# A transformer layer on one core: weight splits moved into the projection stage, and a norm chain cut into fused pieces

### What does this kernel compute?

```python
def _tc_rmsnorm(x, t, gw, gb, bw, bb):
    g = (t @ gw.T + gb)[:, None, :]
    b = (t @ bw.T + bb)[:, None, :]
    inv_rms = jax.lax.rsqrt(jnp.mean(x * x, axis=-1, keepdims=True) + EPS)
    return g * x * inv_rms + b
...
    attn = jnp.einsum('blhd,bmhd->bhlm', q, k) / scale
    p = jax.nn.softmax(attn, axis=-1)
    o = jnp.einsum('bhlm,bmhd->blhd', p, v).reshape(B, L, D)
    return o @ Wo.T
...
    return jax.nn.silu(x @ gate_w.T) * (x @ hid_w.T) @ out_w.T
...
    x = x + _attention(_tc_rmsnorm(x, t, g1w, g1b, b1w, b1b), Wq, Wk, Wv, Wo)
    return x + _swiglu(_tc_rmsnorm(x, t, g2w, g2b, b2w, b2b), gate_w, hid_w, out_w)
...
    x = x + _L0_cond_ref(x, cond_256, ...)
```

### What was edited?

GpSimd splits Wo and weight blocks 0 and 1 at the start of the projection stage, in eight rounds (load, high part, low part, two stores to DRAM), and SyncE loads the parts ready-made where it loaded raw weights; it waits for all the stores before the load of the first q part. Block 0 and 1 are loaded in this way in both batches. Ahead of block 0, chunk 1's residual y1 is loaded. The norm of a chunk is done per slice of 128 features: VectorE scales x1 by g and the inverse root in one instruction, ScalarE adds b and rounds to the high part, VectorE makes the low part in one instruction. The scaled values go to a buffer of their own, so x1 is no longer overwritten, and y + x1 on GpSimd starts when the mean square is there. Chunk 0's squares move from VectorE to ScalarE, and its root comes after the last exponential. The denominators of the last attention step, and their copy, move behind the second gate-up tile.

```diff
-    MEAN_PERIOD = 6
-    ROOT_EXP = 6
+    MEAN_PERIOD = 7
+    SQUARE_EXP = 6 * 2 * HG + 4
...
+            with ExitStack() as early:
+                rig0 = Rig(nc, early, "p1w")
+                pre_raw = rig0.sb("pre_raw", [P, GU])
+                pre_hi = rig0.sb("pre_hi", [P, GU], F32R)
+                pre_lo = rig0.sb("pre_lo", [P, GU], F32R)
...
+
+                def presplit(n, width, src, hi_out, lo_out):
+
+                    if n > 0:
+                        pool.wait_ge(pre_stored, 32 * n)
+                    pool.dma_start(pre_raw[:, 0:width], src).then_inc(pre_in, 16)
+                    pool.wait_ge(pre_in, 16 * n + 16)
+                    pool.tensor_copy(pre_hi[:, 0:width], pre_raw[:, 0:width]).then_inc(pre_hi_done, 1)
+                    pool.wait_ge(pre_hi_done, n + 1)
+                    pool.tensor_tensor(pre_lo[:, 0:width], pre_raw[:, 0:width],
+                                       pre_hi[:, 0:width].bitcast(F32), ALU.subtract
+                                       ).then_inc(pre_lo_done, 1)
+                    pool.wait_ge(pre_lo_done, n + 1)
+                    pool.dma_start(hi_out, pre_hi[:, 0:width].bitcast(F32)).then_inc(pre_stored, 16)
+                    pool.dma_start(lo_out, pre_lo[:, 0:width].bitcast(F32)).then_inc(pre_stored, 16)
+
+                for k in range(KT):
+                    cols = slice(k * D, (k + 1) * D)
+                    presplit(k, D, woT[k * P:(k + 1) * P, :], wo_scr[0, :, cols], wo_scr[1, :, cols])
+                for w in range(2):
+                    presplit(KT + 2 * w, GU, w_blocks[w, :, 0:GU], w_scr[w, 0, :, 0:GU],
+                             w_scr[w, 1, :, 0:GU])
+                    presplit(KT + 2 * w + 1, DN, w_blocks[w, :, GU:], w_scr[w, 0, :, GU:],
+                             w_scr[w, 1, :, GU:])
 
...
                 def start_y(o):
 
-                    pool.wait_ge(gu_free, o_use(o) + 4)
+                    pool.wait_ge(mean_ready, o + 1)
                     ch = o % CPB
-                    pool.tensor_tensor(ys[ch][:, :, :], ys[ch][:, :, :], x1[:, :, :], ALU.add
+                    pool.tensor_tensor(ys[ch][:, :, :], ys[ch][:, :, :], x1_of(o)[:, :, :], ALU.add
                                        ).then_inc(y_init, 1)
 
...
+                start_y(0)
                 start_y(1)
                 normalize(LAST)
-                split(1)
                 start_y(2)
                 start_y(3)
-                for w in range(2, NB + 1):
+                for w in range(2, NB):
                     split(w)
-                for o in range(CPB, O_CHUNKS - 1):
+                for o in range(CPB, O_CHUNKS):
                     start_y(o)
-                split(NB + 1)
-                start_y(O_CHUNKS - 1)
                 for w in range(NB + 2, B * NB):
                     split(w)
...
@@ -505,6 +539,7 @@
                     if n < 3:
                         load_k_part(0, 0, n)
                     elif n < 6:
+                        sp.wait_ge(pre_stored, 32 * (KT + 4))
                         load_q_part(0, n - 3)
...
                 def load_w(w):
-                    if w > 0:
-                        sp.wait_ge(w_split, 2 * w)
+                    if splits(w) > 1:
+                        sp.wait_ge(w_split, 2 * splits(w) - 2)
+                    else:
+                        sp.wait_ge(y_init, 2)
+                        sp.wait_ge(xs_ready, 2 * KT)
+                        sp.wait_ge(squares_summed, 2)
                     sp.dma_start(gu_raw[:, :], w_blocks[w % NB, :, 0:GU]).then_inc(w_in, 16)
                     sp.dma_start(dn_raw[:, :], w_blocks[w % NB, :, GU:]).then_inc(w_in, 16)
+
+                def load_gu(w):
+                    for part_n in range(2):
+                        sp.dma_start(wp[w % 2][part_n][:, 0:GU].bitcast(F32),
+                                     w_scr[w % NB, part_n, :, 0:GU]).then_inc(gu_direct[w % 2], 16)
+
+                def load_dn(w):
+                    for part_n in range(2):
+                        sp.dma_start(wp[w % 2][part_n][:, GU:].bitcast(F32),
+                                     w_scr[w % NB, part_n, :, GU:]).then_inc(dn_direct[w % 2], 16)
...
                     if c == LAST - 2:
-                        sp.dma_start(wo_raw[:, :, :], woT.rearrange("(k p) n -> p k n", p=P)
-                                     ).then_inc(wo_in, 16)
+                        for part_n in range(2):
+                            sp.dma_start(wo_part[:, part_n, :, :].bitcast(F32),
+                                         wo_scr[part_n].rearrange("p (k n) -> p k n", k=KT)
+                                         ).then_inc(wo_in, 16)
                         load_o(0)
...
                 sp.wait_ge(sT_ready, SCORES)
-                load_w(0)
                 load_y(0, 1)
+                load_gu(0)
+                load_dn(0)
...
                 load_y(0, 3)
+                load_o(3)
                 store_o(LAST)
-                load_w(1)
-                load_o(3)
+                sp.wait_ge(smax_ready, O_DEN + 1)
+                for half in range(2):
+                    sp.wait_ge(o_stored[half], 8 * STAGES)
+                load_gu(1)
+                load_dn(1)
                 load_w(2)
                 load_o(4)
-                for w in range(3, NB + 1):
+                for w in range(3, NB):
                     load_w(w)
+                sp.wait_ge(down_done, TILES_B - TPB + TOKENS0)
+                load_gu(NB)
+                load_dn(NB)
                 next_y(0)
-                load_w(NB + 1)
...
+                def square_x1(o):
+                    if o == 0:
+                        act.wait_ge(smax_free, TAIL + KT + MSLOTS + 1)
+                    else:
+                        act.wait_ge(gu_free, o_use(o) + 4)
+                    act.activation(sqs[o % CPB][:, :, :], x1_of(o)[:, :, :], ACT.Square
+                                   ).then_inc(squares_ready, 1)
+
                 def take_root(o, at):
                     act.wait_ge(mean_ready, o + 1)
                     if o > 0:
-                        act.wait_ge(x1_scaled, o)
+                        act.wait_ge(xs_ready, o * KT)
                     act.activation(x1_rms[:, :], at, ACT.Sqrt, scale=1.0 / D, bias=EPS
                                    ).then_inc(root_ready, 1)
 
                 def chunk(c):
                     for n in range(EXPS):
                         i, h = n // HG, n % HG
-                        if c == LAST and n == MEAN_PERIOD * 2 * HG + ROOT_EXP:
-                            take_root(0, smax[:, MEAN_SLOT, :])
+                        if c == LAST and n == SQUARE_EXP:
+                            square_x1(0)
                         act.wait_ge(sT_ready, c * EXPS + n + 1)
                         if h == 0 and not (c == 0 and i < TILES):
 
@@ -721,16 +790,8 @@
 
                 for c in range(STAGES):
                     chunk(c)
+                take_root(0, smax[:, MEAN_SLOT, :])
                 evacuate(LAST)
-
-                act.wait_ge(w_in, 32)
-                act.activation(hi_even[:, 0:GU], gu_raw[:, :], ACT.Copy).then_inc(w_hi0, 1)
-                act.activation(hi_even[:, GU:], dn_raw[:, :], ACT.Copy).then_inc(w_hi0, 1)
-
-                def square_x1(o):
-                    act.wait_ge(gu_free, o_use(o) + 4)
-                    act.activation(sqs[o % CPB][:, :, :], x1[:, :, :], ACT.Square
...
-                def norm_hi_part(o):
-                    b = o // CPB
-                    act.wait_ge(x1_scaled, o + 1)
+                def in_hi_part(o):
+                    b, ch = o // CPB, o % CPB
                     for k in range(KT):
-                        act.activation(x1[:, k, :], x1[:, k, :], ACT.Identity,
-                                       scale=mod[:, b, 2, k:k + 1], bias=mod[:, b, 3, k:k + 1]
-                                       ).then_inc(x1_normed, 1)
-                    act.wait_ge(x1_normed, o * KT)
-                    act.activation(hs[o % CPB][:, 0, :, :], x1[:, :, :], ACT.Copy
-                                   ).then_inc(in_hi, 1)
-
-                def swiglu(t, use, pair):
+                        act.wait_ge(xs_ready, o * KT + k + 1)
+                        act.activation(hs[ch][:, 0, k, :], xss[ch][:, k, :], ACT.Identity,
+                                       bias=mod[:, b, 3, k:k + 1]).then_inc(in_hi, 1)
...
-                    swiglu(t + 1, pair_use(t + 1), (t + 1) % 2)
+                    activate(t + 1, (t + 1) % 2)
                     if chain:
-                        norm_hi_part(chain)
+                        in_hi_part(chain)
+                    a_hi_part(t + 1, pair_use(t + 1), (t + 1) % 2)
...
-                    dve.wait_ge(smax_free, MSLOTS + item + 1)
-                    if f == 0:
-                        dve.tensor_tensor(sum_sq[:, :], x1[:, 0, :], x1[:, 0, :], ALU.mult
-                                          ).then_inc(first_sq, 1)
-                    else:
```

(143 more changed lines are left out.)

101 lines of the change are left out of this document (48 added, 53 removed).

### What did one profiled run look like?

How to read it: one execution, slowest core, us unless ns; L and a number is a source line. 1 busy time by engine, 2 the same in 40 slices (tenths; PEclk the granted TensorE clock), 3 DMA queues, 4 the chain that set the end, 5 groups by cost and what they waited for, 6 DMA issues and landing times.

```text
span 3108.9 us, 39196 instructions
## 1 busy us (share of the span) xinstructions
PE 3018.5 (97%) x14958; PEld 2031.3 (65%) x14958; DVE 2070.3 (67%) x2838; ACT 1407.9 (45%) x2509; POOL 1643.0 (53%) x813
## 2 busy tenths in 40 slices
PE   7999999999999999999999988899999999999999
PEld 5778555555555555555555544678888877888887
DVE  4557888889888898888988886633333365333333
ACT  3221567667666666766666664321111143111111
POOL 2000689989898998989989886311121121211110
PEclk9999999999999999999999998999999999999999
DMA  5474678888888888878888676100001130010001
GB/s 191 176 244 159 135 161 180 165 175 176 167 184 163 175 173 170 183 162 175 172 170 182 129 180 165 71 21 21 21 20 41 52 118 21 22 40 20 20 0 54
DMA packets 125681, 377.05 MB, mean 121 GB/s; under 512 B 11840, under 2 KB 29120, under 8 KB 98768
## 3 DMA queue, kind: packets, MB, share of 16 engines
q0 software_dynamic: 27648, 201.34, 32.1%
q1 hardware_dynamic: 97872, 173.57, 18.8%
HBM read 114.53 MB, written 58.72 MB: 56 GB/s over the span
## 4 chain that ended last, share of the span: by engine, by line
PE 90%; DVE 5%; ACT 3%; issue 1%; DMA 1%; SPq 0%; ACTq 0%; DVEq 0%
PE p_bank L1382 21%; PE p2a_smax L1197 16%; PE p2a_sT L1186 15%; PE p2a_o_ps L1215 15%; PE p_bank L1398 11%; PE p_tile L1151 8%; PE p_bank L1345 2%; PE p2a_smax L1226 2%; ACT p2a_prob L717 1%; DVE p3s_sq L1050 1%; DMA p_y<-in_xT 1%; ACT p3s_sq L732 0%; DVE p_h L1056 0%; DVE p_sum_sq L945 0%; DVE p_x_rms L950 0%
## 5 line engine op out<-in xcount | busy, mean ns | idle before, releaser
L893 DVE TENSOR_REDUCE p_part<-p2a_smax 128x1 f32<-128x512 f32 x2048 | 1247.8, 678 | 106.9 <-PE p2a_smax L1197 103.4
L717 ACT ACTIVATE p2a_prob<-p2a_sT 128x512 f32<-128x512 f32 x2048 | 1060.8, 603 | 489.7 <-PE p2a_sT L1186 469.4
L344 POOL TENSOR_TENSOR p2a_pair_sum<-p2a_prob 128x1024 f32<-128x1024 f32 x384 | 965.2, 2518 | 165.9 <-ACT p2a_prob L717 165.6
L1186 PE MATMUL p2a_sT<-p2a_qbuf,p2a_kbuf 97*128 97x512 f32 x2048 | 747.5, 406 | 9.8 <-ACT p2a_prob L717 9.8
L1197 PE MATMUL p2a_smax<-p2a_kbuf,p2a_qbuf 96*128 96x512 f32 x2048 | 753.9, 410 | 1.9 <-DVE p_part L893 1.5
L1197 PEld LDWEIGHTS p2a_smax<-p2a_kbuf,p2a_qbuf 96*128 96x128 f32 x2048 | 387.2, 189 | 273.3 <-DVE p_part L893 157.8
L1186 PEld LDWEIGHTS p2a_sT<-p2a_qbuf,p2a_kbuf 97*128 97x128 f32 x2048 | 388.6, 190 | 169.1 <-ACT p2a_prob L717 110.3
L1215 PE MATMUL p2a_o_ps<-p2a_prob,p2a_vbuf 128*32 128x512 f32 x4096 | 497.2, 603 | 0.0
L344 POOL TENSOR_TENSOR p2a_total<-p2a_prob 128x1024 f32<-128x1024 f32 x128 | 329.6, 2805 | 294.0 <-ACT p2a_prob L717 293.9
L1067 DVE TENSOR_TENSOR p_act_sb<-p_bank,p_act_sb 128x512 f32<-128x512 f32 x128 | 88.3, 690 | 520.6 <-ACT p_act_sb L762 520.6
L762 ACT ACTIVATE p_act_sb<-p_bank 128x512 f32<-128x512 f32 x128 | 76.6, 598 | 716.6 <-PE p_bank L1382 716.5
(11 more groups left out here) (102 smaller groups left out, 2895.1 us busy)
## 6 DMA issues: line engine op xcount, KB each, us to landing
p2a_total<-p2a_pair_sum POOLq DMA_DIRECT2D x192, 1024.0 KB, 7.4
qk_scr<-p_out_qk SPq DMA_DIRECT2D x128, 256.0 KB, 2.7
p2a_kbuf<-qk_scr SPq DMA_DIRECT2D x96, 256.0 KB, 11.2
p2a_qbuf<-qk_scr SPq DMA_DIRECT2D x96, 256.0 KB, 5.2
p_gu_raw<-in_w_blocks SPq DMA_DIRECT2D x16, 1024.0 KB, 5.0
p_xc<-in_xT SPq DMA_DIRECT2D x8, 1024.0 KB, 5.4
v_scr<-p_out_v SPq DMA_DIRECT2D x32, 256.0 KB, 2.0
p2a_vbuf<-v_scr SPq DMA_DIRECT2D x32, 256.0 KB, 12.0
```

What stands on the lines that cost most here:

```text
L344: pool.tensor_tensor(out, prob[:, at, heads, :], prob[:, at + 1, heads, :], ALU.add).then_inc(pair_added, 1)
L717: act.activation(prob[:, i % TILES, h, :], sT[:, s_bank(n), :], ACT.Exp, scale=SCALE).then_inc(exp_done, 1)
L893: dve.tensor_reduce(part[:, k // KC, k % KC:k % KC + 1], smax[:, slot, :], AX_X, ALU.max).then_inc(smax_free, 1)
L1186: pe.matmul(sT[:, s_bank(n), :], kbuf[c // CPB % 2][:, h, i * P:(i + 1) * P], qbuf[c % 4][:, h, :], start=True, stop=True).then_inc(sT_rea ...
```

### What were the times without the change?

| what | value |
|---|---|
| time, median of 3 runs | 3112.83 us (3104.39 to 3113.28) |
| the profiled execution | 3110.71 us, span 3108.9 us |
| TensorE busy in the span | 3018.5 us (97%) |
| chain that ended last | PE 90%, DVE 5%, ACT 3%, issue 1%, DMA 1% |
| TensorE busy, 1880 to 1920, 1920 to 1960, 1960 to 2000, 2000 to 2040 us | 31.5, 29.1, 37.6, 29.6 of 40 us each |
| granted clock in these four | 0.83, 0.86, 0.97, 0.88 |
| TensorE busy, 2500 to 2560 and 2560 to 2620 us | 57.6 and 54.3 of 60 us each |
| its longest waits at 2500 to 2640 us | 6.6 us for the summed squares (four times), 2.4 us for DVE's a |
| norm of one chunk at 1980 to 2007 us, in the chain | squares 1.93, sum 3.44, root 0.61 after a 1.28 table load, reciprocal 3.36, scaling 2.29, ACT 2.83 + 1.93, low part 2.30 us |
| GpSimd on one block of 128x2048 | hi part 1.9 us, lo part 4.6 us |

### What did the forecast say?

TensorE bounds the kernel, losing mostly where attention hands over to SwiGLU. About 25 us there plus 3 between batches, less 3 and 1 in costs, nets about 24: 3112.8 becomes 3089 us, 8 in 10 between 3070 and 3106.

### What happened to the run time?

Change in run time: -1.2%.

The changed kernel takes 3074.67 us (median of 5 runs, 3065.7 to 3076.09) against 3111.7 us before: 37.0 us less, ratio 0.9879 with a 95% interval of 0.9866 to 0.9892. The traced execution is the shortest of the five (3065.7 us, span 3063.9 us), 9 us under the median, so the differences between the two traces add up to 45.0 us and not to 37.0. In the spans of the two traces, 3108.9 and 3063.9 us, TensorE's idle time falls from 90.4 to 55.5 us (span less busy time) and its busy time from 3018.5 to 3008.4 us. Of these 45.0 us, 15.2 lie ahead of the last score product of attention, which starts at 1911.8 us before and at 1896.6 us after; 7.5 lie between it and the first gate-up product, and 22.3 behind that. TensorE's idle time falls by 12.4, 1.2 and 21.3 us in these three stretches.

What follows compares the result with a forecast made beforehand.

Steps and rivals of the forecast that it cites:

- five waits: TensorE's waits where attention hands over to SwiGLU, 7.0 + 6.8 + 6.5 + 5.6 + 5.4 = 31.3 us; about 25 us counted off.
- The term with the wrong sign: First tile may wait for block 0's ready-made parts, 3 MB, about as long as for the split; 3 us taken back.
- Denominators: Last denominators move behind ready work and their copy comes earlier; 10 us off waits of 5.6 and 5.4 us.
- The norm: At the attention-SwiGLU handover, the fused norm overlaps ScalarE's two passes with VectorE's; 4 us off a 7.0 us wait.
- The passage between the batches: TensorE waits 6.6 us for summed squares; GpSimd's addition no longer runs beside that sum; 3 us off.
- Wo: VectorE no longer splits Wo ahead of the first output projection; 5 us off a 6.8 us wait.
- Squares: Chunk 0's squares leave VectorE's long chain of sums, which held the first mean; 6 us off a 6.5 us wait.
- The projection stage: A cost of 1 us where GpSimd was idle and the DMA engines were 0.55 busy.
- The stall of some 35 us: GpSimd's rounds end late, SyncE's queue stops, projection stalls: about 3124 us; slower by over 0.3% given 0.06.
- The clock: At the passage between the batches, a denser TensorE may win back a little of the clock, 0.83 there; no size.

### Why was the prediction right, and where its sum was not?

The time lies in the range that was given (3070 to 3106 us) and on the forecast side, for the reason that was given: waits of TensorE in the two passages. The sum named 24 us and the change brought 37.0. Most terms came out larger than counted, and 3074.7 lies less than 5 us from the lower end; the width of the range took that up, not the sum.

**The main cause.** TensorE works in program order, and in the passage from attention to SwiGLU it stood before products whose inputs other engines had still to make. The change makes these inputs earlier or puts other products first. Between the two traces TensorE's idle time falls by 34.9 us: 12.4 ahead of attention's last score product, 1.2 from there to the first gate-up tile, 12.2 in the rest of that passage and 9.0 in the passage between the batches. All five waits that the prediction summed to 31.3 us are gone, and two new ones, of 5.9 and 4.4 us, have come. Its busy time falls by another 10.1 us.

No part alone does it. The largest that was put back in its old order is the ready-made parts of weight blocks 0 and 1: with them loaded raw and split again by ScalarE and GpSimd the kernel took 3094.2 us, 19.6 us over the changed kernel's 3074.7 (ratio to the kernel before 0.9948, 0.9932 to 0.9964, against 0.9879, 0.9866 to 0.9892). In that run TensorE waited 12.0 us for chunk 0's normed h where the changed kernel waits 4.4, 11.4 us for a (the input of the down product) where it waits 5.9, and 5.5 us for a between the batches where it does not wait. Some of it belongs to the experiment, in which ScalarE split the weights ahead of a norm that VectorE did before the change, and chunk 1's residual sum lay in the shared buffer again; how much was not measured.

**The term with the wrong sign.** The prediction said that the first tile may wait for the ready-made parts "about as long as it did for the split", because they are twice the bytes, and took back 3 us. In the changed kernel's trace the parts that the tile needs landed about 3 us before it started, and it did not wait for them. GpSimd's two subtractions on block 0 (4.49 + 2.33 us in the trace before) left the passage, and in the run with the blocks raw they stretched VectorE's low part of h from 2.73 to 7.62 us. So a cost was counted where there was a gain, of at most 19.6 us by that run. The sum lacked 13 us; how they divide among the terms is not shown, since the costs of putting parts back overlap.

**Denominators: 10 us counted, 12.7 measured.** With the last softmax denominators in front of the first tile again, and their copy behind VectorE's second gate (the product that makes a), the kernel took 3087.4 us. The first tile then started 27.1 us after the last score product; with the blocks raw instead 27.6; before the change 27.4; in the changed kernel 19.9. In the trace before, the denominators started 23.9 us after the last score product and held the tile to 27.4, and the split weights were ready at 24.7. By that trace, moving the denominators alone could gain 2.7 us at the tile and the ready-made weights alone nothing, which the list of waits cannot show, since it names the last one only. Both had to go, and this is one reason why the costs of putting parts back (2.6 + 7.0 + 12.1 + 12.7 + 19.6 = 54 us) add up to more than the gain of 37.

**The norm: 4 us counted, 12.1 measured.** With the norm done on the whole chunk instead of slice by slice, and the old order on ScalarE, the kernel took 3086.7 us. The prediction took the 4 us off one listed wait of 7.0 us. The trace of that run has 9.6 us of waits for normed chunks, 7.5 of them at chunk 0, where the changed kernel has 4.4, and a first tile 3.1 us later; the waits for a, 4.6 us, are no longer than the changed kernel's 5.9. With the whole-chunk norm in the new order, where ScalarE norms ahead of making the high part of a, it took 3109.6 us, no gain that its interval tells from none (0.9983 to 1.0004): the short pieces are what makes this order possible.

**The passage between the batches: 3 us counted, 7.0 measured.** The mechanism was right: with GpSimd's y + x1 started early again, VectorE's summed squares took 3.79 us instead of 1.23, TensorE waited 6.6 us for them at this passage instead of not at all, and the kernel took 3081.7 us. That time covers both passages, but in the first TensorE's waits for the sums and for a are 6.0 us against 5.9.

**Wo: 5 us counted, 2.6 measured and not told apart from none.** With Wo split by VectorE again the kernel took 3077.3 us (0.9874 to 0.9904). The prediction read the wait of 6.8 us ahead of the first output projection as the split's. In four traced runs with Wo ready-made the wait was still there, 6.0 to 7.6 us: what holds the product there is the low part of the attention output, a subtraction that takes 2.29 us elsewhere and took 21.6 us beside GpSimd's additions and ended 0.1 us ahead of the product. In the changed kernel's own trace it took 11.4 us and the wait is gone.

**Squares and the projection stage.** The wait of 6.5 us for chunk 0's mean shows in no trace after the change; its worth was not measured apart. The projection stage was charged 1 us and paid nothing: TensorE was busy 29.37 of 30 us at 120 to 150 us, as before. The stall of some 35 us that was feared there, a figure for which the prediction had no row, did not come: GpSimd's last store was issued at 160.9 us and took 6.0 us to land, and SyncE issued its first q load at 184.3 us (184.1 before).

**The clock.** Over the whole trace the mean granted clock went from 0.990 to 0.996. At 1920 to 1960 us, where the changed kernel is 23 us further on, TensorE was idle 10.9 us before and 0.5 us after, and the granted clock went from 0.86 to 0.98. TensorE's busy time fell by 10.1 us for as many matmuls (14,958 and 14,960 recorded). So waits that were taken away seem to have paid a second time, as the prediction hinted without a number; no run took the clock apart from them.

### What carries over to other kernels?

When an in-order engine waits for several inputs at one place, read when each of them was ready, not only which came last: here the last denominators started 23.9 us after the last score product and ended at 27.4, and the split weights were ready at 24.7 us, so taking away one of the two could move the tile by 2.7 us at most, and the list of waits named one. A chain on a side engine that stands ahead of that engine's other duty must be short; the same norm cost 12 us behind that duty and 35 us ahead of it. Work that only clashes with another engine can be moved beside an instruction for which nobody waits, rather than removed; that paid between the batches (6.6 us of waits against none) and not in the first passage, where TensorE waits for either instruction (6.0 us against 5.9).

### What did the runs show of the hardware?

VectorE's subtraction of 128x2048 with two inputs in SBUF took 2.29 us, 11.4 us or 21.6 us. The long one stands at the start of the last attention step. Its start and length in the changed kernel's trace, those of the next chunk's below it, and then GpSimd's instructions beside the first:

```profile
1838.52 11.42 DVE L993 TENSOR_TENSOR p_h<-p_o_raw,p_h 128x2048 fp32r<-128x2048 f32 x1
...
1875.09 2.29 DVE L993 TENSOR_TENSOR p_h<-p_o_raw,p_h 128x2048 fp32r<-128x2048 f32 x1
```

```profile
1838.62 4.68 POOL L391 TENSOR_TENSOR p2a_pair_sum<-p2a_prob 128x1024 f32<-128x1024 f32 x2
...
1843.84 2.70 POOL L391 TENSOR_TENSOR p2a_pair_sum<-p2a_prob 128x1024 f32<-128x1024 f32 x1
1846.18 1.59 POOL L407 TENSOR_TENSOR p2a_o_sb<-p2a_o_sb,p2a_den_sb 128x512 f32<-128x512 f32 x1
1847.88 4.29 POOL L391 TENSOR_TENSOR p2a_total<-p2a_prob 128x1024 f32<-128x1024 f32 x1
```

The same two engines in the run with the denominators in front of the first tile:

```profile
1838.55 21.60 DVE L993 TENSOR_TENSOR p_h<-p_o_raw,p_h 128x2048 fp32r<-128x2048 f32 x1
```

```profile
1846.25 1.60 POOL L407 TENSOR_TENSOR p2a_o_sb<-p2a_o_sb,p2a_den_sb 128x512 f32<-128x512 f32 x1
1847.49 2.69 POOL L391 TENSOR_TENSOR p2a_total<-p2a_prob 128x1024 f32<-128x1024 f32 x1
```

In the first, GpSimd's next addition starts at 1847.88 us, VectorE gets through ahead of it, and the addition takes 4.29 us. In the second it starts 0.39 us earlier and takes 2.69 us, and VectorE waits on. The Trainium skill, page SBUF — State Buffer, section "Summary: rules for kernel authors", says that when a VectorE instruction has two SBUF inputs while a GpSimd instruction reads SBUF, the second to issue blocks until the first is done. The pairwise case agrees. The low part of a, 0.69 us alone, took 4.89 us when it began 0.26 us into a GpSimd addition:

```profile
1926.54 4.61 POOL L429 TENSOR_TENSOR p_y<-p_y,p3s_x_first 128x2048 f32<-128x2048 f32 x1 [16.43 <-PE p_bank L1419]
```

```profile
1926.80 4.89 DVE L1109 TENSOR_TENSOR p_a<-p_act_sb,p_a 128x512 fp32r<-128x512 f32 x1 [0.70 <-ACT p_a L825]
```

VectorE's reciprocal, with one tensor input, took 3.35 us beside GpSimd's additions (at 1899.66 us of the changed kernel) and 3.34 us without (at 1934.55 us). The subtraction above goes further than the page's rule: it waited through several GpSimd instructions in a row.

In the five traced runs with a part put back where the first subtraction of this step took 21.6 us, TensorE then waited 6.0 to 11.1 us at the first output projection; in the changed kernel's trace and in that with the blocks raw it took 11.4 us and TensorE did not wait. Whether this is why the changed kernel's trace is 9 us shorter than its median was not tried by itself. In the trace before, the first subtraction, Wo's, took 11.40 us as well, the attention output's behind it 9.23 us, and TensorE waited 6.8 us.
